# A row of indices, x of slot 0 turned third, the last slot outside the loops: one change to a gathered two-layer residual kernel

## The chip, the core and the metric

One core of a Trainium2 chip. The metric is the device time of one launch in microseconds (us). The kernel before took 804.54 us, the median of three runs (803.55 to 805.41). The profile that is read here comes from one more execution of it, which took 806.59 us; its span, from the first to the last instruction, is 804.9 us, so 1.7 us lie around the span.

## What is computed

128 samples x of 64 rows by 1024. Each sample has an index of a condition (0 to 15) and an index of an adapter (3 to 7). Every sample is multiplied by the 64x64 matrix of its condition, added to itself, and the result by the 1024x1024 matrix of its adapter, and added again:

```python
W = weights[condition];  x = x + jnp.einsum('bct,bcd->bdt', x, W)
w = weight[adapter_ids]; x = x + jnp.einsum('bsi,boi->bso', x, w)
```

The kernel adds the identity to both kinds of matrices, so that each layer is one product. It turns the order round: z = x times the adapter matrix first, then y = the condition matrix times z.

## The kernel before, in words

**Slots.** The samples are sorted on the chip by adapter, and two samples of the same adapter (2 x 64 = 128 rows) make a slot; 66 slots here, of which 62 hold two samples (a pair) and four hold one. A table (`table`, `table_i`) says for each slot its samples, conditions, adapter group and how many chunks of the next adapter's matrix are made ready in it. One DMA moves the table into one partition (`slot_row`, semaphore `table_moved`), VectorE finishes two of its columns (L864, L867), and `table_ready` says that it can be used. `look` (L203 to L209) loads fields of a slot into registers of an engine.

**One slot.** SyncE (SP) issues eight DMAs for its x (`load_x`, L389 to L400) and four for a chunk (128 rows) of the next matrix, if one is due (`load_chunks`, L402 to L422). VectorE (DVE) turns chunk and x, ScalarE (ACT) writes the upper part of the numbers (`w_hi`, `xt_hi`), and GpSimd (POOL) the rest (`w_lo`, `xt_lo`), since the products run in a shorter format: a pair's z is 8 tiles x 3 products (hi by hi, hi by lo, lo by hi) for each of its two halves of 512 columns, 48 matmuls in all (`sum_z`). ACT and DVE copy z out of PSUM in two parts (`keep_z_hi`, `keep_z_lo`), TensorE (PE) makes y in four matmuls (`sum_y`), and ACT and DVE bring the two halves of y together (`begin_y`, `finish_y`), after which it is stored. PE works in this order: first half of z of slot s, y of slot s-1, second half of z of slot s. On DVE, a slot is: turn a chunk if there is one, z of the first half, y of the slot before, turn x, z of the second half, strictly in that order.

**The start.** Slot 0 is made in another way. Two DMAs bring the indices, one per partition. DVE makes a table `member` of samples by adapters, PE counts it (L456, L457), and DVE finds the first adapter in use (`first_row`, L706), which SP needs for loading the eight chunks of the first matrix (`load_first`). DVE then ranks the samples (up to `hot`, L735), PE gathers the table's rows (L460, L461), and DVE ends the table (L743 to L768). Its first row gives the two samples of slot 0 (`first_samples_i`, L751). Here nine turns are made on PE in the order `TURN_ORDER`: chunks 0 to 5, x of slot 0, chunks 6 and 7, each of them eight transposes against the identity into one of three pairs of PSUM banks. Each turn i is copied out by ACT (`keep_first_hi(i)`) and by DVE (`keep_first_lo(i)`), both in the order of the turns; a turn needs the bank pair that the third last one left. Chunks 6 and 7 go where chunks 0 and 1 were, so their DMAs wait for these turns. POOL adds the identity to each chunk when it has landed (L283); between chunks 5 and 6 it makes the list of groups (L292 to L306). Slot 0's z waits for `FOR_FIRST_HALF` = 7 turns' copies.

**Queues around the start.** On SP: the indices, the condition weights, a wait for `first_known`, chunks 0 to 5, a wait for `samples_made`, x of slot 0, chunks 6 and 7, a wait for `table_ready`, x of slot 1, waits for `groups_ready` and for all turns, then x of slot 2, a chunk, x of slot 3, a chunk, and so on. On DVE: the index work, the sum of condition weights and identity (L738), the table, turns 0 to 5's `lo`, the two operations that end the table (L864, L867), then the `lo` of x, 6 and 7.

**The end.** The loops run over pairs of slots from slot 2 on, slots 0 and 1 standing ahead of them. After the last slot, ACT stores the y of the slot before (L670), PE makes the last y, and ACT and DVE finish it; the last store is issued in four pieces by SP and ACT (`store_last`). DVE turns one more x that nobody uses before it takes the last half of z (L818).

Of the kernel before, what the change touches and what calls it, by code (L numbers as in the profile page):

```python
# [5 lines left out]
P = 128  # L6
# [12 lines left out]
def conditional_residual_kernel(nc, x, cond_ids, adapter_ids, cond_w, adapter_w, out):  # L19
# [36 lines left out]
    with ExitStack() as ctx:  # L56
# [44 lines left out]
        ids = sb("ids", [P, 2])  # L101
        wrap = sb("wrap", [P, 2])
# [29 lines left out]
        countdown = sb("countdown", [1, NAD])  # L132
        countdown_used = sb("countdown_used", [1, NAD])
        first_from_end = sb("first_from_end", [1, 1])
# [12 lines left out]

        ids_loaded = sem("ids_loaded")
# [45 lines left out]
        TURNED_AHEAD, STORED_AHEAD = 2, 16  # L194
# [8 lines left out]
        def look(eng, s, *fields):  # L203
# [5 lines left out]
            return values  # L209

# [25 lines left out]
        def store_last(eng, k, pairs_past):  # L236

            s = 2 * pairs_past + 1
            *samples, stores = look(eng, s, SAMPLE_A, SAMPLE_B, STORES)
            rows = slice(k * C, (k + 1) * C)  # L240
            to = out_rows[bass.ds(samples[k] * C, C), :]
            with eng.If(stores > k):
                for n in range(NH):
                    eng.wait_ge(y_made, PER_Y * (2 * pairs_past + 1) + 2 * n + 1 + k)
                    eng.dma_start(to[:, n * HALF:(n + 1) * HALF], y[1][rows, n * HALF:(n + 1) * HALF]
                                  ).then_inc(last_stored, 16)
# [6 lines left out]
        MEMBER_STEP = 5  # L253
# [103 lines left out]
        def _(sp):  # L357
            for h in range(2):
                sp.sem_inc(y_stored[h], STORED_AHEAD)
            with nc.allow_non_contiguous_dma(reason="one index per partition"):  # L360
                sp.dma_start(ids_i[:, 0:1], adapter_ids.rearrange("(b u) -> b u", u=1)).then_inc(ids_loaded, 16)
                sp.dma_start(ids_i[:, 1:2], cond_ids.rearrange("(b u) -> b u", u=1)).then_inc(ids_loaded, 16)
# [13 lines left out]
            for c in range(6):  # L376
                load_first(c)
# [53 lines left out]

            sp.wait_ge(groups_ready, 1)
# [9 lines left out]
            store_last(sp, 0, pairs_past)  # L442
# [9 lines left out]
        def _(pe):  # L452
# [32 lines left out]
            def sum_z(h, n, buf, pair):  # L485


                for t in range(KT):
# [8 lines left out]
                mm.then_inc(z_summed, 1)  # L497

            def sum_y(s, pair):

                for n in range(NH):
# [7 lines left out]
            def slot(j, h, before, second=False):  # L509
# [11 lines left out]
                def y_before(pair):  # L521
                    if not second:
                        pe.wait_ge(y_made, PER_Y * before)
# [3 lines left out]
                for_both(stores_before, y_before)  # L527
                for_both(stores, lambda pair: sum_z(h, 1, buf, pair))

            for i in range(len(TURN_ORDER)):  # L530
                turn_first(i)

            pe.wait_ge(table_ready, 1)
            stores, = look(pe, 0, STORES)
# [5 lines left out]
            def second_half(pair):  # L540
# [4 lines left out]
            for_both(stores, second_half)  # L545
# [6 lines left out]
            stores, = look(pe, 2 * pairs_past + 1, STORES)  # L552

            def y_last(pair):
                pe.wait_ge(y_made, PER_Y * (2 * pairs_past + 1))
                sum_y(2 * pairs_past + 1, pair)

            for_both(stores, y_last)

        @block.scalar  # L560
        def _(act):

            act.wait_ge(consts_made, CONSTS)
# [353 lines left out]
```

## Time and profile before

| what | number |
|---|---|
| median of three runs | 804.54 us |
| the profiled execution, its span | 806.59 us, 804.9 us |
| TensorE busy, VectorE, ScalarE, GpSimd | 97%, 74%, 57%, 31% of the span |
| first matmul of slot 0's z | 29.33 us after the start |
| end of the last matmul of z | 794.8 us |
| mean granted TensorE clock | 0.997 |

The busy share of TensorE is a share of time in which a matmul was under way; since matmuls overlap, their pace is read from start to start. "Idle before" in brackets is the time that an engine stood still before the row, with what ended it. A row with x8 joins eight instructions that followed each other. A letter q behind an engine (SPq, ACTq) is its instruction queue, where DMAs are issued.

### The profile page before, as it was taken

What the parts mean: (1) busy time and instruction counts of PE and PEld (TensorE: products, weight loads), DVE (VectorE), ACT (ScalarE), POOL (GpSimd) and SP (SyncE); (2) the same over time, 40 slices, a digit from 0 to 9 for tenths busy, and PEclk for the clock granted to TensorE, in tenths of its full rate; (3) what the DMA queues carried; (4) which work ended last, traced back from release to release, by engine and by line L of the source; (5) the groups of instructions that cost most, each with busy time, mean ns of one, the idle gap of its engine ahead of it and who ended that gap; (6) DMA issues with size and microseconds to landing.
All of it is one profiled execution on the core that took longest, in us unless ns stands there. A gap on an engine that the chain in (4) does not pass through costs nothing.

```text
span 804.9 us, 19306 instructions
## 1 busy us (share of the span) xinstructions
PE 781.7 (97%) x3448; PEld 645.3 (80%) x3449; DVE 593.2 (74%) x700; ACT 457.9 (57%) x771; POOL 249.6 (31%) x156
## 2 busy tenths in 40 slices
PE   4899999999999999999999999999999999999995
PEld 4778788888888888888888888888888888888884
DVE  6668988778887677788876788887576756765665
ACT  2446657565665465656655576565554554555554
POOL 1224453235434202354341233543122122112210
PEclk9999999999999999999999999999999999999998
DMA  6434553444343324443432445433332233233223
GB/s 194 121 104 127 150 147 106 134 136 148 118 125 104 92 64 135 138 143 112 136 104 82 129 121 151 143 99 97 104 96 75 77 104 100 62 99 104 75 82 78
DMA packets 73953, 90.89 MB, mean 113 GB/s; under 512 B 13780, under 2 KB 64468, under 8 KB 73940
## 3 DMA queue, kind: packets, MB, share of 16 engines
q1 hardware_dynamic: 63616, 57.45, 23.7%
q10 hardware_dynamic: 10324, 33.30, 14.9%
q8 instruction: 4, 0.07, 0.0%
q14 instruction: 9, 0.07, 0.0%
HBM read 57.15 MB, written 33.55 MB: 113 GB/s over the span
## 4 chain that ended last, share of the span: by engine, by line
PE 89%; DMA 4%; SPq 3%; issue 2%; DVE 1%; ACTq 0%; DVEq 0%; POOL 0%; ACT 0%; POOLq 0%
PE first_ps L493 14%; PE first_ps L494 14%; PE z_ps L493 14%; PE z_ps L494 14%; PE z_ps L496 13%; PE first_ps L496 13%; PE y_ps L505 7%; DMA w_nat<-in_L_cond_weight_dram 2%; DMA y<-in_L_cond_weight_dram 1%; SPq L398 1%; SPq L415 1%; SPq L206 0%; SPq L373 0%; DVE w_turned L803 0%; DMA ids_i<-in_itok_B_dram 0%
## 5 line engine op out<-in xcount | busy, mean ns | idle before, releaser
L316 POOL TENSOR_TENSOR xt_lo<-x_turned,xt_hi 128x1024 fp32r<-128x1024 f32 x61 | 146.7, 2405 | 257.9 <-ACT xt_hi L585 256.7
L493 PE MATMUL z_ps<-w_hi,xt_hi 128*128 (+1 forms) x528 | 205.8, 390 | 0.0
L493 PE MATMUL first_ps<-w_hi,xt_hi 128*128 x528 | 205.6, 389 | 0.1
L494 PE MATMUL z_ps<-w_lo,xt_hi 128*128 (+1 forms) x528 | 205.4, 389 | 0.0
L494 PE MATMUL first_ps<-w_lo,xt_hi 128*128 x528 | 205.4, 389 | 0.0
L834 DVE TENSOR_TENSOR y<-y_ps,y 64x512 f32<-64x512 f32 x256 | 176.0, 689 | 34.7 <-ACT y L603 28.7
L496 PE MATMUL z_ps<-w_hi,xt_lo 128*128 (+1 forms) x512 | 199.2, 389 | 0.0
L496 PE MATMUL first_ps<-w_hi,xt_lo 128*128 x480 | 186.8, 389 | 0.0
L603 ACT ACTIVATE y<-y_ps 64x512 f32<-64x512 f32 x256 | 151.5, 593 | 11.7 <-issue 2.9
L590 ACT ACTIVATE z_parts<-first_ps 64x512 fp32r<-64x512 f32 x132 | 78.4, 594 | 129.7 <-PE y_ps L505 98.3
L590 ACT ACTIVATE z_parts<-z_ps 64x512 fp32r<-64x512 f32 x132 | 78.4, 594 | 127.8 <-PE y_ps L505 94.7
L818 DVE STREAM_TRANSPOSE x_turned<-x_in 128x1024 f32<-128x1024 f32 x67 | 144.2, 2152 | 4.2 <-DMA x_in<-in_x_dram 2.3
L826 DVE TENSOR_TENSOR z_parts<-first_ps,z_parts 64x512 fp32r<-64x512 f32 x132 | 90.9, 689 | 73.9 <-ACT z_parts L590 70.6
L826 DVE TENSOR_TENSOR z_parts<-z_ps,z_parts 64x512 fp32r<-64x512 f32 x132 | 90.9, 689 | 73.0 <-ACT z_parts L590 69.9
L333 POOL TENSOR_TENSOR w_lo<-w_turned,w_hi x32 | 77.3, 2414 | 195.3 <-ACT w_hi L581 195.3
L493 PEld LDWEIGHTS z_ps<-w_hi,xt_hi 128*128 128x128 f32 x528 | 99.1, 188 | 21.4 <-issue 0.8
L493 PEld LDWEIGHTS first_ps<-w_hi,xt_hi 128*128 128x128 f32 x528 | 99.1, 188 | 21.3 <-issue 0.8
L494 PEld LDWEIGHTS first_ps<-w_lo,xt_hi 128*128 128x128 f32 x528 | 99.1, 188 | 20.5
L494 PEld LDWEIGHTS z_ps<-w_lo,xt_hi 128*128 128x128 f32 x528 | 99.1, 188 | 20.4
L496 PEld LDWEIGHTS z_ps<-w_hi,xt_lo 128*128 128x128 f32 x512 | 96.1, 188 | 20.0
L496 PEld LDWEIGHTS first_ps<-w_hi,xt_lo 128*128 128x128 f32 x480 | 90.1, 188 | 18.7
L585 ACT ACTIVATE xt_hi<-x_turned 128x1024 fp32r<-128x1024 f32 x66 | 70.1, 1062 | 50.0 <-DVE x_turned L818 49.9
(117 smaller groups left out, 353.5 us busy)
## 6 DMA issues: line engine op xcount, KB each, us to landing
x_in<-in_x_dram SPq DMA_DIRECT2D x536, 64.0 KB, 2.6
out_dram<-y ACTq DMA_DIRECT2D x126, 256.0 KB, 3.6
w_nat<-in_L_cond_weight_dram SPq DMA_DIRECT2D x128, 128.0 KB
w_nat<-in_L_cond_weight_dram SPq DMA_DIRECT2D x4, 512.0 KB, 8.1
w_turned<-in_L_cond_weight_dram SPq DMA_DIRECT2D x2, 512.0 KB, 7.4
y<-in_L_cond_weight_dram SPq DMA_DIRECT2D x2, 512.0 KB, 10.8
x_turned<-in_L_cond_weights_dram SPq DMA_DIRECT2D x2, 256.0 KB, 3.8
x_in<-in_x_dram SPq DMA_DIRECT2D x2, 256.0 KB, 9.8
```

What stands on the lines that cost most here:

```text
L316: nc.gpsimd.tensor_tensor(xt_lo[h][:], x_turned[h][:], xt_hi[h][:].bitcast(F32), ALU.subtract).then_inc(xt_lo_made, 1)
L333: nc.gpsimd.tensor_tensor(of_chunk(w_lo, k), turned(k), of_chunk(w_hi, k).bitcast(F32), ALU.subtract).then_inc(chunk_lo_made, 1)
L493: nc.tensor.matmul(to, xt_hi[h][:, t, :], whi, start=(t == 0), stop=False)
L494: mm = nc.tensor.matmul(to, xt_hi[h][:, t, :], wlo, start=False, stop=last and not pair)
L496: mm = nc.tensor.matmul(to, xt_lo[h][:, t, :], whi, start=False, stop=last)
L505: mm = nc.tensor.matmul(y_ps[n][k if pair else 0][:], w0_parts[:, k], z_parts[:, n, k], start=pair or k == 0, stop=pair or k == 1)
L585: nc.scalar.activation(xt_hi[h][:], x_turned[h][:], ACT.Copy).then_inc(xt_hi_made, 1)
L590: nc.scalar.activation(z_parts[rows_of(k), n, k], z_banks[h][n][rows_of(k)], ACT.Copy).then_inc(z_hi_made, 1)
L603: nc.scalar.activation(y[h][rows_of(k), n * HALF:(n + 1) * HALF], y_ps[n][k][rows_of(1 - k)], ACT.Copy).then_inc(y_begun, count)
L818: nc.vector.transpose(x_turned[h][:].rearrange("p t (b m) -> p b t m", m=BLOCK), x_in[h][:].rearrange("p (b m t) -> p b t m", b=BLOCKS, m= ...
L826: nc.vector.tensor_tensor(z_parts[rows_of(1 - k), n, k], z_banks[h][n][rows_of(k)], z_parts[rows_of(k), n, k].bitcast(F32), ALU.subtract). ...
L834: nc.vector.tensor_tensor(own, y_ps[n][k][rows_of(k)], own, ALU.add).then_inc(y_made, count)
```

## The change

The change does six things. (1) The adapter indices are also loaded as one row into one partition, by the first DMA on SP, and DVE takes the first adapter (a minimum over the row) and the places of the first two samples of it from that row, without PE; the loads of one index per partition move to ACT's queue. (2) x of slot 0 is issued behind chunks 0 and 1 and turned third; `FOR_FIRST_HALF` becomes 5. (3) PE gathers the table's rows behind turn 0, and DVE takes `lo` of turn 0 ahead of the rest of the table. (4) The condition weights' sum (L738) moves on DVE ahead of the last `lo`, their upper part on ACT behind all turns; the table's last two operations move behind all `lo`. (5) SP waits only for `table_moved` before x of slot 1, and for `table_ready` after it; PE and DVE read slot 0's number of samples from `table_i`. (6) The loops start with slot 1, the last slot stands behind them with its first y made in the middle of its second half of z and finished in pieces, and the unused turn of x at the end is gone; SP stores the y of the last slot but one.

The diff, cut to its core, first the turn order and the names:

```diff
-        TURN_ORDER = [0, 1, 2, 3, 4, 5, X0, 6, 7]
+        TURN_ORDER = [0, 1, X0, 2, 3, 4, 5, 6, 7]
-        FOR_FIRST_HALF = 7
+        FOR_FIRST_HALF = 5
+        ids_row_i = x_in[1][0:1, 0:B].bitcast(I32)
+        ids_row, wrap_row, wrapped_row, clipped_row, place_row, of_first, after_one = [
+            x_in[1][0:1, k * B:(k + 1) * B] for k in range(1, 8)]
...
+        def look_first_stores(eng):
+            return eng.value_load(table_i[0:1, STORES:STORES + 1], min_val=0, max_val=2)
```

On SP:

```diff
-                sp.dma_start(ids_i[:, 0:1], adapter_ids.rearrange("(b u) -> b u", u=1)).then_inc(ids_loaded, 16)
-                sp.dma_start(ids_i[:, 1:2], cond_ids.rearrange("(b u) -> b u", u=1)).then_inc(ids_loaded, 16)
+            sp.dma_start(ids_row_i, adapter_ids.rearrange("(u b) -> u b", u=1)).then_inc(ids_row_loaded, 16)
...
-            for c in range(6):
+            for c in range(2):
                 load_first(c)
             sp.wait_ge(samples_made, 1)
...
-            for c in range(6, CHUNKS_PER_GROUP):
+            for c in range(2, CHUNKS_PER_GROUP):
                 load_first(c)
-            sp.wait_ge(table_ready, 1)
+            sp.wait_ge(table_moved, 16)
...
             load_x(1, 1)
+            sp.wait_ge(table_ready, 1)
             sp.wait_ge(groups_ready, 1)
...
-            store_last(sp, 0, pairs_past)
+            store_y(sp, 2 * pairs_past, 0)
+            sample, _, stores = look(sp, 2 * pairs_past + 1, SAMPLE_A, STORES)
+            store_last(sp, 0, pairs_past, sample, stores)
```

On PE:

```diff
-            pe.wait_ge(hot_made, 1)
-            nc.tensor.matmul(firsts_ps, hot[0], vals[:], start=True, stop=True)
-            nc.tensor.matmul(seconds_ps, hot[1], vals[:], start=True, stop=True).then_inc(gathered, 1)
...
+            turn_first(0)
+            pe.wait_ge(hot_made, 1)
+            nc.tensor.matmul(firsts_ps, hot[0], vals[:], start=True, stop=True)
+            nc.tensor.matmul(seconds_ps, hot[1], vals[:], start=True, stop=True).then_inc(gathered, 1)
+            for i in range(1, len(TURN_ORDER)):
                 turn_first(i)
...
-            slot(0, 1, 0, second=True)
             pairs_past = look_pairs_past(pe)
             with pe.Fori(0, pairs_past) as i:
-                slot(i + 1, 0, 2 * i + 1)
-                slot(i + 1, 1, 2 * i + 2)
+                _, stores, buf = slot(i, 1, 2 * i)
+                second_half(1, stores, buf)
+                _, stores, buf = slot(i + 1, 0, 2 * i + 1)
+                second_half(0, stores, buf)
+            s, stores, buf = slot(pairs_past, 1, 2 * pairs_past)
+            def last_half(pair):
+                sum_z(1, 1, buf, pair, range(0, KT // 2))
+                pe.wait_ge(y_made, PER_Y * (2 * pairs_past) + (2 + MADE_AHEAD))
+                sum_y(s, pair, (0,))
+                sum_z(1, 1, buf, pair, range(KT // 2, KT))
+                pe.wait_ge(y_made, PER_Y * (2 * pairs_past) + (PER_Y + MADE_AHEAD))
+                sum_y(s, pair, (1,))
```

On ACT:

```diff
+                act.dma_start(ids_i[:, 0:1], adapter_ids.rearrange("(b u) -> b u", u=1)).then_inc(ids_loaded, 16)
+                act.dma_start(ids_i[:, 1:2], cond_ids.rearrange("(b u) -> b u", u=1)).then_inc(ids_loaded, 16)
             act.wait_ge(consts_made, CONSTS)
-            act.wait_ge(w0_with_1, 1)
-            nc.scalar.activation(w0_all[:, :, 0], w0_nat, ACT.Copy).then_inc(w0_hi_made, 1)
+            nc.scalar.activation(warmed[:], ones[:, 0:1], ACT.Copy)
...
+            def last_half(pair):
+                across(s, 1, 0, pair)
+                keep_z_hi(s, 1, 1)
+                across(s, 1, 1, pair)
```

On DVE:

```diff
+            dve.wait_ge(ids_row_loaded, 16)
+            row_link(nc.vector.tensor_copy(ids_row, ids_row_i))
+            row_link(nc.vector.tensor_scalar(wrap_row, ids_row_i, 0.0, float(NAD), ALU.is_lt, ALU.mult))
+            row_link(nc.vector.tensor_tensor(wrapped_row, ids_row, wrap_row, ALU.add))
+            row_link(nc.vector.tensor_scalar(clipped_row, wrapped_row, 0.0, float(NAD - 1), ALU.max, ALU.min))
+            row_link(nc.vector.tensor_reduce(first_id[:], clipped_row, AX_X, ALU.min))
             dve.wait_ge(ids_loaded, 32)
...
+            nc.vector.tensor_copy(first_row[:], first_id[:]).then_inc(first_known, 1)
...
+            row_link(nc.vector.tensor_reduce(places[:, 0:1], of_first, AX_X, ALU.min))
+            row_link(nc.vector.scalar_tensor_tensor(out=after_one, in0=of_first, scalar=places[:, 0:1],
+                                                    in1=of_first, op0=ALU.is_gt, op1=ALU.mult))
+            row_link(nc.vector.tensor_reduce(second_place[:], after_one, AX_X, ALU.min))
...
+            nc.vector.tensor_scalar(first_samples_i[:], places[:], 2.0 * B, None, ALU.add).then_inc(samples_made, 1)
             dve.wait_ge(counted, 1)
...
-            dve.wait_ge(w0_loaded, 2 * 16)
-            nc.vector.tensor_tensor(w0_nat, w0_nat,
-                                    two_ident[:].rearrange("p (n d) -> p n d", n=1).to_broadcast([P, NCOND, C]),
-                                    ALU.add).then_inc(w0_with_1, 1)
+            keep_first_lo(0)
             dve.wait_ge(gathered, 1)
...
-            for i in range(TURN_OF[X0]):
+            for i in range(1, TURN_OF[X0]):
                 keep_first_lo(i)
+            keep_x0_lo(TURN_OF[X0])
+            for i in range(TURN_OF[X0] + 1, len(TURN_ORDER) - 1):
+                keep_first_lo(i)
+            dve.wait_ge(w0_loaded, 2 * 16)
+            nc.vector.tensor_tensor(w0_nat, w0_nat,
+                                    two_ident[:].rearrange("p (n d) -> p n d", n=1).to_broadcast([P, NCOND, C]),
+                                    ALU.add).then_inc(w0_with_1, 1)
+            keep_first_lo(len(TURN_ORDER) - 1)
             dve.wait_ge(table_moved, 16)
...
             dve.wait_ge(table_ready, 1)
-            keep_x0_lo(TURN_OF[X0])
-            for i in range(TURN_OF[X0] + 1, len(TURN_ORDER)):
-                keep_first_lo(i)
...
+            def last_half(pair):
+                add(s, 1, 0, pair)
+                keep_z_lo(s, 1, 1)
+                add(s, 1, 1, pair)
```

## Rows read from the trace of the kernel before

**Rows 1.** Busy time by stretch: us, busy us of each engine (instructions), granted clock, DMA share, GB/s.

```profile
29.33:84.18 54.85, 54.09 (x235) 42.99 (x233) 39.46 (x40) 27.74 (x46) 18.50 (x11) 1.00 0.38 115
84.18:794.80 710.62, 710.61 (x3134) 588.22 (x3134) 528.92 (x577) 415.29 (x700) 224.55 (x120) 1.00 0.38 110
```

**Rows 2.** Chain of waits that ended last, in order of time: start, us, what.

```profile
26.27 0.23 DVE slot_row L867
...
31.72 0.48 SPq L206
...
33.43 0.32 SPq L398
...
84.18 0.49 PE y_ps L505
```

**Rows 3.** Timeline of the start, index work: start, us, engine, line, operation [idle before].

```profile
3.75 0.17 DVE L687 CAST ids<-ids_i 128x2 f32<-128x2 int32 x1 [3.64 <-DMA ids_i<-in_itok_B_dram]
...
6.52 0.17 DVE L703 TENSOR_SCALAR cnt<-z_ps 128x8 f32<-128x8 f32 x1 [1.25 <-PE z_ps L457]
...
7.09 0.14 DVE L706 TENSOR_SCALAR first_row<-first_from_end 1x1 int32<-1x1 f32 x1
...
8.27 0.92 SPq L373 DMA_DIRECT2D w_nat<-in_L_cond_weight_dram  x2
...
10.24 0.28 DVE L735 TENSOR_SCALAR x_turned<-x_turned,pos 128x128 f32<-128x128 f32 x1
...
11.63 0.17 DVE L743 COPY got<-z_ps 128x5 f32<-128x5 f32 x1
...
13.53 1.23 SPq L384 DMA_DIRECT2D x_in<-in_x_dram  x2
...
14.18 0.17 DVE L768 CAST table_i<-table 128x9 int32<-128x9 f32 x1
...
14.38 1.40 ACTq L654 DMA_DIRECT2D slot_row<-table_i  x1
...
15.83 1.08 ACT L573 ACTIVATE w_hi<-y_ps 128x512 fp32r<-128x512 f32 x2 [0.77 <-PE y_ps L474]
```

**Rows 4.** Timeline of the start, weights and turns, same columns.

```profile
10.44 1.22 DVE L738 TENSOR_TENSOR x_turned<-x_turned,two_ident 128x1024 f32<-128x1024 f32 x1
...
11.73 0.45 POOL L283 TENSOR_TENSOR w_nat<-w_nat,ident 128x128 f32<-128x128 f32 x1 [9.26 <-DMA w_nat<-in_L_cond_weight_dram]
...
12.24 1.97 PE L474 MATMUL first_ps<-ident,w_nat 128*128 128x128 f32 x8 [0.64 <-POOL w_nat L283]
...
27.17 2.41 PE L474 MATMUL y_ps<-ident,w_nat 128*128 128x128 f32 x16 [0.26 <-POOL w_nat L283]
...
27.90 0.46 POOL L283 TENSOR_TENSOR w_nat<-w_nat,ident 128x128 f32<-128x128 f32 x1 [0.79 <-DMA w_nat<-in_L_cond_weight_dram]
...
28.55 1.94 DVE L778 TENSOR_TENSOR w_lo<-y_ps,w_hi 128x512 fp32r<-128x512 f32 x3
```

**Rows 5.** PE and DMA by stretch: us, PE busy (matmuls), granted clock, DMA share, GB/s.

```profile
16.00:18.00 2.00, 0.96 (x5) 1.00 1.03 414
...
22.00:24.00 2.00, 0.94 (x8) 1.00 0.98 197
```

**Rows 6.** Timeline of the end on DVE, ACT and PE, columns as in rows 3.

```profile
791.57 2.85 DVE L834 TENSOR_TENSOR y<-y_ps,y 64x512 f32<-64x512 f32 x4 [0.35 <-ACT y L603]
794.46 2.10 DVE L818 STREAM_TRANSPOSE x_turned<-x_in 128x1024 f32<-128x1024 f32 x1
...
799.32 2.85 DVE L834 TENSOR_TENSOR y<-y_ps,y 64x512 f32<-64x512 f32 x4 [1.32 <-ACT y L603]
...
795.00 1.21 ACT L590 ACTIVATE z_parts<-first_ps 64x512 fp32r<-64x512 f32 x2 [1.61 <-PE first_ps L496]
...
798.70 2.44 ACT L603 ACTIVATE y<-y_ps 64x512 f32<-64x512 f32 x4 [2.49 <-PE y_ps L505]
...
797.33 0.50 PE L505 MATMUL y_ps<-z_parts,w_parts 128*128 128x512 f32 x1 [1.91 <-DVE z_parts L826]
```

More of the change, by code:

```diff
@@ L359, in _ @@
                 sp.sem_inc(y_stored[h], STORED_AHEAD)
-            with nc.allow_non_contiguous_dma(reason="one index per partition"):
-                sp.dma_start(ids_i[:, 0:1], adapter_ids.rearrange("(b u) -> b u", u=1)).then_inc(ids_loaded, 16)
-                sp.dma_start(ids_i[:, 1:2], cond_ids.rearrange("(b u) -> b u", u=1)).then_inc(ids_loaded, 16)
+            sp.dma_start(ids_row_i, adapter_ids.rearrange("(u b) -> u b", u=1)).then_inc(ids_row_loaded, 16)
+            with nc.allow_non_contiguous_dma(reason="rows of one condition"):
                 for lo in (0, C):
@@ L483, in for_both, with sum_z @@
                     work(False)
-            def sum_z(h, n, buf, pair):
-                for t in range(KT):
+            def sum_z(h, n, buf, pair, tiles=range(KT)):
+                for t in tiles:
                     whi = w_hi[:, bass.ds(buf, 1), t, n * HALF:(n + 1) * HALF].rearrange("p a o -> p (a o)")
@@ L496, in sum_z, with sum_y @@
                         mm = nc.tensor.matmul(to, xt_lo[h][:, t, :], whi, start=False, stop=last)
-                mm.then_inc(z_summed, 1)
-            def sum_y(s, pair):
-                for n in range(NH):
+                if last:
+                    mm.then_inc(z_summed, 1)
+            def sum_y(s, pair, halves=range(NH)):
+                for n in halves:
                     for k in range(2):
@@ L507, in sum_y, with slot @@
                         mm.then_inc(y_summed, 1)
-            def slot(j, h, before, second=False):
+            def slot(j, h, before):
                 s = 2 * j + h
@@ L521, in y_before @@
                 def y_before(pair):
-                    if not second:
-                        pe.wait_ge(y_made, PER_Y * before)
+                    pe.wait_ge(y_made, PER_Y * before + MADE_AHEAD)
                     sum_y(before, pair)
@@ new lines, in _, with row_link, row_linked @@
+            row_chain = [0]
+            def row_link(ins):
+                row_chain[0] += 1
+                ins.then_inc(row_step, 1)
+            def row_linked():
+                dve.wait_ge(row_step, row_chain[0])
+            dve.wait_ge(consts_made, CONSTS)
+            nc.vector.tensor_scalar(col2, col_i[:], 2.0, None, ALU.mult)
+            row_link(nc.vector.tensor_scalar(place_row, col_i[0:1], -2.0 * B, None, ALU.add))
+            link(nc.vector.tensor_copy(row[:], row_i[:]))
+            link(nc.vector.tensor_copy(col[:], col_i[:]))
@@ L827, in keep_z_lo, with add @@
                                             z_parts[rows_of(k), n, k].bitcast(F32), ALU.subtract).then_inc(z_lo_made, 1)
+            def add(s, h, n, pair):
+                for k in range(2 if pair else 1):
+                    dve.wait_ge(y_begun, PER_Y * s + (2 * n + k + 1 if pair else 2 * n + 2))
+                    own = y[h][rows_of(k), n * HALF:(n + 1) * HALF]
+                    nc.vector.tensor_tensor(own, y_ps[n][k][rows_of(k)], own, ALU.add).then_inc(y_made, 1 if pair else 2)
             def finish_y(s, h):
[L831 to L834 removed]
                 stores, = look(dve, s, STORES)
@@ L838, in finish_y @@
                     for n in range(NH):
-                        for k in range(2):
-                            add(k, n, 2 * n + k + 1, 1)
+                        add(s, h, n, True)
                 with dve.Else():
                     for n in range(NH):
-                        add(0, n, 2 * n + 2, 2)
+                        add(s, h, n, False)
             def turn_chunks(s):
```

189 lines of the change are left out of this document (107 added, 82 removed).

## The prediction, made blind

> **What bounds the kernel now.** I read the busy time by stretch first. From 84.18 to 794.80 us TensorE (PE) is busy for 710.61 of 710.62 us: 3134 matmuls, one each 0.2267 us, and no wait at all [rows 1]. Nothing in the change removes a matmul, so these 711 us stay, and only the stretch ahead of 84 us and the last 10 us can move. Next I read the chain of waits for the first stretch [rows 2]. It does not run through PE. It leaves VectorE (DVE) at 26.27 + 0.23 = 26.50, where the table's last column is written, goes down SyncE's queue (x of slot 1, a lookup at 31.72, x of slot 2 from 33.43, chunks and more x) and comes back to PE only at 84.18, in y of slot 3. PE had its first matmul of z at 29.33, behind the turns, and from there to 84.18 it had 9 half sums of 24 and 15 matmuls of y to start: 231 x 0.2267 = 52.4 us of 54.85. So it stood still for 2.5 us in all, waiting for what SyncE brings. **The first stretch is worth what it does to SyncE's x of slot 2, not what it does to PE's start**, as long as PE starts no later than it does relative to that. Last I read the timeline of the start, for what sets 26.50, and that of the end [rows 3, 4, 6].
>
> **The index row.** Now the indices come at 3.75, the first adapter is known at 7.09 + 0.14 = 7.23, and the first chunk is issued at 8.27, 1.04 later [rows 3]. The row's DMA stands first on SyncE, one issue earlier than the pair that ended at 3.75; I take 3.2, by when DVE has done the four constant operations ahead of it. Then five operations follow each other (sign, add, clip, minimum, cast). No row shows a minimum over 128 elements; the nearest are dependent small ones, 0.19 from start to start (6.52 to 7.09 is three steps), and a 128-wide one of 0.28 [rows 3]. That makes 4.2 to 4.7; I take 4.4, as the widths are small. The first chunk goes out at 5.45: 2.8 us sooner. The per-partition indices are needed by about 4.1 and now come from ScalarE's queue, which is idle then: nothing, and one for one if they land later.
>
> **x of slot 0 moved up.** Its two DMAs wait for the samples, which DVE finds from the row in some twelve more operations, at about 6.7 (bounds 6.2 to 7.7). SyncE issues chunks 0 and 1 until 6.5, then x at about 7.7 (1.04 behind its wait, as the first chunk), and with 1.3 for the two of them (13.53, 1.23 [rows 3]) chunk 2 at 9.0. The 1.05 MB of chunks 0 and 1 keep the DMA engines at work until then: 1.05 MB at 414 GB/s are 2.5 us [rows 5], from about 7.0 to 9.5, and x is behind them. So the move costs nothing, unless the samples come after 8.5; from there each us is lost. With the same transfers in line, all landings come 2.8 sooner: chunk 0 at 8.9 instead of 11.73, chunk 7 at 25.1 instead of 27.90 [rows 4]. PE ends the turns then at 26.5, or 27.6 if GpSimd's list of groups, which stands between chunks 5 and 6 on its queue, holds the last two additions. PE makes all nine turns ahead of z, so that slot 0's first half needs only five of them changes nothing.
>
> **The table, moved back.** The gather now stands behind turn 0. Turn 0 is 9.4 to 11.4 (1.97 us [rows 4]), the gather takes 1.1 (10.52 to 11.63 [rows 3]), and DVE has `lo` of turn 0 until 12.75. So the table begins at 12.75 instead of 11.63, takes 2.5 (2.7 now, less two small steps), and is ready at 15.3 instead of 14.35. On ScalarE its DMA stands ahead of turn 1's copy, and it holds that queue for 1.40: 14.38 to 15.78, the next copy at 15.83 [rows 3]. I carry this over: turn 1 is copied from 16.75, DVE's `lo` of it starts at 17.4. DVE then has, in this order, eight more `lo` at 1.29 (0.647 a half [rows 4]), one lookup of some 0.5 (SyncE's at 31.72 takes 0.48 [rows 2]), the condition weights' sum of 1.22 [rows 4], which now stands here and was hidden before, and the table's last two operations, 0.5: 17.4 + 10.3 + 0.5 + 1.2 + 0.5 = **29.9**. By the landings alone it would be 25.1 + 3.2 + 0.5 = 28.8 (27.90 to the end of the last `lo`, 28.55 + 4 x 0.647, is 3.2 now). DVE's queue decides, and `table_ready` comes at 29.9 instead of 26.50, later by 3.4.
>
> **SyncE's queue.** What stood behind that wait was x of slot 1, 26.50 to 31.72, 5.2 us [rows 2]. It now waits for the table's move only, about 18, and is over by 23. Behind `table_ready` stay the lookups from 31.72 to 33.43, 1.7 [rows 2]. So x of slot 2 goes out at 29.9 + 0.1 + 1.7 = 31.7 or 31.8 instead of 33.43: **1.6 us sooner**. What follows is the same instructions as now, so y of slot 3 comes 1.6 sooner too, and with it all the rest. PE, 1.7 to 2.8 sooner, isn't late. Bounds: 3.0, if ScalarE's DMA doesn't hold the copy (28.5); 0, if `table_ready` slips by another 1.6.
>
> **Loops.** Loops begin one slot sooner, the same work in the same order on each engine. DVE is busy for 529 and ScalarE for 415 of 711 us, and PE waits for neither [rows 1]: nothing. If the cover went, the price would be the loop's own jump, 31 times.
>
> **The end.** Now: the last matmul of z ends about 795.0 and ScalarE copies z in 1.21, but DVE is in the unused turn of x until 796.56, so PE waits 1.91 until 797.33 with y's second half, and behind it stand four copies from 798.70 and four additions from 799.32, ending at 802.17; from there to the end of the span it is 2.7 [rows 6]. After: 12 of the last 24 matmuls are over at 792.1; PE then waits for two additions of the y before, 791.57 + 2 x 0.71 = 793.0, so 0.95 is lost; y's first half costs 0.45 here, and z ends at 796.4. ScalarE's copies of z end at 797.65, DVE's part behind the second of them at 798.45 (0.71, as an addition), y at 799.0 (0.50), then two copies (0.6 each), 800.3, and the last addition, 801.1. With 2.7 behind it: 803.8 instead of 804.9, **1.1 less**. Bounds: 2.0 if PE needn't wait, 0.3 if lookups fall into the chain. The store that SyncE takes over is issued by 796 and covered.
>
> **Sum.** 1.6 + 1.1 = 2.7 from the profiled 806.59: 803.9. That execution is 2.05 above the median of the runs; I take the difference over to the median: 804.54 - 2.7 = **801.8**.
>
> **A rule weighed.** PE's waits ahead of y grow, as it starts 0.1 to 1.2 further ahead of SyncE: 2.5 becomes 2.6 to 3.7 us, over two or three y. In the rows the longest wait ahead of a y is 1.91 at the end, and the matmul after it took 0.50 [rows 6]; early transposes go at 1.97 for eight, late ones at 2.41 for sixteen [rows 4], while the granted clock reads 1.00 between them [rows 5]. The Trainium skill, "TensorE: Matmul & The Clock Gate", section "Why this matters for your kernels", warns that an idle gap between bursts puts the engine back to half its clock, which speaks against this change. By the row the wait costs only itself; by that rule the forecast would become rival E.
>
> **The rivals.** *B: the lead arrives whole.* If DVE's queue isn't the bound, x of slot 2 comes 2.8 sooner: 804.54 - 2.8 - 1.1 = 800.6. For it: ScalarE's hold of 1.40 may not recur. Against: the 1.22 and the lookup are in the line. *C: the start gains nothing.* `table_ready` at 31.5, x of slot 2 as late as now, only the end gained: 803.4. For it: the typical run is 2 us below the profiled one, and if that is faster transfers in the start of before (414 against 197 GB/s [rows 5]), before has part of this lead already. *D: slower.* The transfers are the bound and run at 197 GB/s throughout: 4.72 MB are 24 us, chunk 7 lands at 31.0, `table_ready` is 34.7, x of slot 2 at 36.5, 3.1 later; less the 1.1, 806.5. It turns into a loss from `table_ready` at 32.6. Against it: 414 GB/s in the same stretch. *E: a half sum at half pace* behind a wait, 24 x 0.2267 = 5.4 more: 807.2; against it, the rows of this wait today.
>
> **How the numbers follow.** Forecast 0.50 (its own range 800.6 to 803.2), B 0.17, C 0.24, D 0.06, E 0.03. A measurement of this kernel tells 0.2%, 1.6 us, from no change, so faster is below 802.9: 0.45 of the forecast's half and B, 0.62. Same: the rest of it, C and a little of D, 0.30; slower 0.08. The range 800.0 to 804.2 leaves out the lower end of B, the upper of C, and D and E.
>
> **What would show it.** Right: first chunk issued near 5.5; `table_i` near 15.3, later than now; turn 1's copy right behind the table's DMA; `table_ready` near 30 behind DVE's last `lo`; x of slot 2 near 31.8; y of slot 3 near 82.5 with waits for `z_parts` still ahead of it; the last addition about 5 us behind z's end. Wrong: `table_ready` under 28.5 or over 32, no wait of PE ahead of y of slot 3 (then PE's start decides), or waits in the loop.

## The result, and the profile after

| | before | after |
|---|---|---|
| median | 805.70 us (six runs, 803.55 to 807.70) | **802.09 us** (six runs, 801.83 to 803.42) |
| the profiled execution, its span | 806.59, 804.9 us | 801.83, 800.1 us |

The ratio is 0.9956, its 95% interval 0.9939 to 0.9972: faster by 3.6 us, between 2.3 and 4.9. The forecast was 801.8, with 2.7 to be gained.

The busy time by stretch of the kernel after, from the first matmul of z to y of slot 3, to the last matmul of z, to the end (columns as in [rows 1]):

```profile
24.93:80.23 55.30, 54.05 (x232) 43.43 (x233) 42.14 (x46) 28.32 (x47) 18.67 (x11) 1.00 0.38 113
80.23:792.55 712.32, 711.01 (x3135) 587.70 (x3134) 530.00 (x578) 414.44 (x702) 224.59 (x119) 1.00 0.37 110
792.55:800.10 7.55, 1.16 (x3) 0.37 (x2) 2.75 (x4) 2.37 (x4) 0.00 (x0) 0.74 0.49 120
```

As before, the middle has no wait but one, of 1.3 us in the last slot, which is new. So the gain lies at the two ends. The chain of waits of the kernel after, in the first stretch (start, us, what), answers to [rows 2]:

```profile
5.67 3.19 DMA w_nat<-in_L_cond_weight_dram
...
15.42 1.41 ACTq L682
16.87 0.61 ACT w_hi L620
17.50 0.69 DVE w_lo L735
...
29.17 0.48 SPq L214
...
30.88 0.32 SPq L428
...
55.18 0.70 DVE z_parts L902
56.02 0.47 PE y_ps L535
```

It still avoids TensorE (PE): from the first chunk through ScalarE's queue with the table's DMA, VectorE's low parts, the finished table, to x of slot 2 at 30.88 on SyncE. It was 33.43 [rows 2]. The chain comes back to PE in y of slot 1 and not in y of slot 3. The links that the prediction had put numbers on, in the timeline of VectorE (DVE) of the kernel after:

```profile
17.50 1.29 DVE L735 TENSOR_TENSOR w_lo<-y_ps,w_hi 128x512 fp32r<-128x512 f32 x2 [2.00 <-ACT w_hi L620]
19.00 1.29 DVE L863 TENSOR_TENSOR xt_lo<-y_ps,xt_hi 128x512 fp32r<-128x512 f32 x2 [0.20 <-ACT xt_hi L620]
20.20 1.28 DVE L735 TENSOR_TENSOR w_lo<-first_ps,w_hi 128x512 fp32r<-128x512 f32 x2
21.40 2.47 DVE L735 TENSOR_TENSOR w_lo<-y_ps,w_hi 128x512 fp32r<-128x512 f32 x4
...
26.18 1.21 DVE L944 TENSOR_TENSOR x_turned<-x_turned,two_ident 128x1024 f32<-128x1024 f32 x1
27.31 1.28 DVE L735 TENSOR_TENSOR w_lo<-y_ps,w_hi 128x512 fp32r<-128x512 f32 x2
28.51 0.27 DVE L950 TENSOR_TENSOR slot_row<-slot_row 1x69 int32<-1x69 int32 x1
28.82 0.22 DVE L953 COPY slot_row<-slot_row 1x70 int32<-1x70 int32 x1
```

DVE stands still for 2.00 until ScalarE's copy of turn 1, which the table's DMA held. The table is ready at 28.82 + 0.22 = 29.04. The timeline of TensorE, two rows that answer to [rows 4], and the first matmul of z:

```profile
18.34 1.22 PE L503 MATMUL y_ps<-ident,w_turned 128*128 128x128 f32 x8 [1.97 <-DVE w_lo L735]
...
24.93 0.49 PE L522 MATMUL z_ps<-w_hi,xt_hi 128*128 128x512 f32 x1 [0.29 <-issue]
```

PE too waits 1.97 in the turns, for DVE's low part of turn 1. Its z starts 4.4 sooner than before (29.33 [rows 1]), but that is not what the whole time gets, as the experiments show.

### The profile page after: what moved, and what is told of

Same layout as the page of the kernel before. It is cut to its first block, busy times and chain, and to the rows that moved or that the text cites. A ratio compares the mean times of both kernels' runs of the same rounds, so it can differ in the third digit from the quotient of the medians.

```text
span 800.1 us, 19241 instructions
## 1 busy us (share of the span) xinstructions
PE 780.0 (97%) x3448; PEld 644.1 (80%) x3449; DVE 593.5 (74%) x708; ACT 455.8 (57%) x772; POOL 249.7 (31%) x156
## 4 chain that ended last, share of the span: by engine, by line
PE 92%; DVE 3%; issue 1%; DMA 1%; SPq 1%; ACT 0%; ACTq 0%; POOL 0%; DVEq 0%; POOLq 0%
PE first_ps L522 14%; PE first_ps L523 14%; PE z_ps L522 14%; PE z_ps L523 14%; PE z_ps L525 14%; PE first_ps L525 13%; PE y_ps L535 7%; DMA w_nat<-in_L_cond_weight_dram 1%; DVE w_lo L735 1%; SPq L428 0%; DVE y L909 0%; SPq L445 0%; DVE z_parts L902 0%; DVE x_turned L894 0%; PE first_ps L503 0%
## 5 line engine op out<-in xcount | busy, mean ns | idle before, releaser
L894 DVE STREAM_TRANSPOSE x_turned<-x_in 128x1024 f32<-128x1024 f32 x66 | 142.4, 2157 | 2.8 <-DMA x_in<-in_x_dram 0.9
```

The source lines that it names most:

```text
L894: nc.vector.transpose(x_turned[h][:].rearrange("p t (b m) -> p b t m", m=BLOCK), x_in[h][:].rearrange("p (b m t) -> p b t m", b=BLOCKS, m= ...
```

## The experiments

All kernels of this section carry one addition to how a slot's fields are loaded, told with the first of them. Times are medians; in brackets stand the ratio to the kernel before on the same chip and its 95% interval. "The base" is the changed kernel with that addition, timed on two chips, where the kernel before took 805.98 and 805.91 us. Experiments 2 and 4 ran on the first of these chips, 3 and 8 on the second, and 5 to 7 on a third, where the kernel before took 805.16. For 5 and 7 the kernel of experiment 6 (802.99 us) is therefore the nearer base: it has the same end, and its x of slot 2 goes out 0.3 us ahead of the base's.

**1. The base, and the kernel before with the same addition.**

```diff
+            if fields[0] == CHUNKS_BEFORE:
+                return values[0] & 1023, values[1]
+            if fields[-1] == GROUP:
+                return values[0], values[1] & 63
             return values
```

> The changed kernel, with one addition that every kernel of these experiments carries: the looked-up number of the first chunk and of the group is cut to its low bits (an AND on a register, once a slot and engine). If that costs nothing, the time is that of the changed kernel, 0.9956 of the kernel before, and the trace has the first matmul of z at 24.9, the table ready at 29.0, x of slot 2 issued at 30.9. If register work ahead of a slot counts, the time is higher by up to some 0.1 us for each of the 116 slots' worth of waits, and PE has waits at the starts of slots. It also tells whether the start's transfers move as fast again as in the changed kernel's first trace (chunk 7's addition at 21.3).

> The same kernel as after_again, once more, as the base for the others of this set on one chip. Expected 802.5 to 803.9, as there (802.64 to 803.93), and the first matmul of z at 25.0, the table ready at 29.1. If the 1.3 us by which after_again lies above the changed kernel (802.09) came from that chip and not from the AND on the registers, it is near 802.1 here.

> The kernel before with the same AND, timed. If the AND costs both kernels alike (1.3 us in after_again), this is near 807.1 and the changed kernel with it (803.4) is 3.7 less; if only the changed kernel pays for it, this is near 805.7. The stretch of slow transfers (193 to 218 GB/s from 18 to 24 us) should be there a third time.

> The kernel before with the same addition. Its first trace had a stretch, from 18 us on, in which the DMA engines moved 197 to 218 GB/s, and POOL's addition of chunk 7 stood at 27.9. If that stretch belongs to the kernel's order of transfers, it is there again and chunk 7's addition is within 0.5 us of 27.9; if it belongs to that one execution, chunk 7's addition stands near 25 here and the first matmul of z near 27, with the time lower by about 2 us.

The base took 803.40 and 803.34 us (0.9964, 0.9951 to 0.9977; 0.9973, 0.9962 to 0.9984), the kernel before with the addition 806.17 against 805.91 without it (1.0004, 0.9993 to 1.0015). So no cost of the addition shows in the kernel before; the changed kernel without it was 1.3 lower, in a set of its own, with intervals that overlap. The traces show where some of it lies: near 49 us TensorE waits 1.32 and 0.47 us for GpSimd's low part of x in the two traces of the base, and not at all in the kernel after. Why stays open. (The expectation's 0.1 us and 116 slots come from no row; the kernel has 66 slots.) The single profiled time of the kernel before with it was 807.95. The stretch of slow transfers was there in all three traces of this order: 218, 195 and 216 GB/s from 18 to 20 us.

**2. VectorE's sum into its gap.** This moves the finished table and leaves PE's start.

```diff
+            dve.wait_ge(w0_loaded, 2 * 16)
+            nc.vector.tensor_tensor(w0_nat, w0_nat, ...).then_inc(w0_with_1, 1)
             for i in range(1, TURN_OF[X0]):
                 keep_first_lo(i)
...
-            dve.wait_ge(w0_loaded, 2 * 16)
-            nc.vector.tensor_tensor(w0_nat, w0_nat, ...).then_inc(w0_with_1, 1)
             keep_first_lo(len(TURN_ORDER) - 1)
```

> VectorE's sum on the condition weights (1.21 us, now at 26.2, between the low parts of the last two turns) goes ahead of its first low part, into the 2.0 us in which it has nothing to do (15.5 to 17.5). The first low part stays at 17.5, TensorE's first matmul of z at 24.9; the table is ready at 27.8 and not at 29.0, x of slot 2 is issued near 29.7. If the worth of the start is set by x of slot 2, as the prediction has it, the time falls by 1.2; if it is set by TensorE's start, the time stays (within 0.2).

802.11 us (0.9950, 0.9938 to 0.9962): 1.3 less than the base. DVE's timeline of this kernel:

```profile
15.50 1.21 DVE L943 TENSOR_TENSOR x_turned<-x_turned,two_ident 128x1024 f32<-128x1024 f32 x1
17.57 1.29 DVE L739 TENSOR_TENSOR w_lo<-y_ps,w_hi 128x512 fp32r<-128x512 f32 x2 [0.87 <-ACT w_hi L624]
...
27.76 0.22 DVE L957 COPY slot_row<-slot_row 1x70 int32<-1x70 int32 x1
```

The table is ready 1.1 sooner, x of slot 2 goes out at 29.93 (31.03 in the base), and PE's first matmul of z stays at 25.01. PE's start didn't move, so the gain came with the table.

**3. SyncE waits for the finished table again**, ahead of x of slot 1.

```diff
-            sp.wait_ge(table_moved, 16)
+            sp.wait_ge(table_ready, 1)
...
             load_x(1, 1)
-            sp.wait_ge(table_ready, 1)
```

> One part of the change undone: SyncE waits for the finished table ahead of x of slot 1, as in the kernel before, and not only for its move. The table stays ready at 29.1. The prediction's claim is that the later table costs nothing because x of slot 1 no longer stands behind it. If so, x of slot 1 (5.2 us of issues and a lookup) now goes out from 29.2, x of slot 2 near 36, 5 us later than in after_again, and the time rises by 4 to 5.2: 807.4 to 808.6. Rival, that TensorE's start or its own pace decides the first slots: rise under 2.

808.30 us (1.0038, 1.0026 to 1.0050), 5.0 above the base, with PE's first matmul of z at 25.03 once more and x of slot 2 5.1 later:

```profile
36.18 0.32 SPq L432 DMA_DIRECT2D x_in<-in_x_dram  x1
```

The queue is priced as claimed. This kernel also shows what a long wait does to the clock. TensorE by stretch (us, busy, granted clock, DMA share, GB/s), then its timeline:

```profile
40.00:42.00 2.00, 0.17 (x1) 0.50 0.33 84
42.00:44.00 2.00, 2.00 (x5) 0.50 0.05 16
44.00:46.00 2.00, 2.00 (x7) 0.58 0.24 75
46.00:48.00 2.00, 2.00 (x10) 1.00 0.40 126
```

```profile
41.84 0.79 PE L525 MATMUL first_ps<-w_hi,xt_hi 128*128 x1 [5.65 <-POOL xt_lo L351]
42.42 0.63 PE L526 MATMUL first_ps<-w_lo,xt_hi 128*128 x1
...
45.77 0.39 PE L525 MATMUL first_ps<-w_hi,xt_hi 128*128 x1
```

Behind 5.65 us of idle time the granted clock is 0.50, 1.2 instead of 2.4 GHz, and nine matmuls take 45.77 - 41.84 = 3.93 us instead of 9 x 0.2267 = 2.04.

**4. The lead of the first chunk undone**, x of slot 0 still third.

```diff
+            sp.wait_ge(samples_made, 1)
+            _, first_samples = nc.values_load_multi_w_load_instructions(...)
             for c in range(2):
                 load_first(c)
-            sp.wait_ge(samples_made, 1)
-            _, first_samples = nc.values_load_multi_w_load_instructions(...)
```

> The lead of the first chunk undone: SyncE waits for the samples of slot 0 ahead of the first two chunks, so they are issued near 8.0 and not at 5.7; the order of transfers and of turns stays. Theory Q, that ScalarE's queue sets the start (the table's DMA holds it until 16.8, the copy of turn 1 and VectorE's low parts follow, and TensorE's turns follow these): copy of turn 1 still near 16.9, table ready near 29.0, x of slot 2 near 30.9; only chunk 7's addition goes from 21.3 to 23.6, and TensorE's first matmul of z from 24.9 to near 26.2. The time then rises by 0 if x of slot 2 is what counts, and by 1.2 if TensorE's start counts. Theory L, that the landings set the start: each turn, the table's end and the first matmul of z come 2.3 later, and the time rises by 2.3.

805.71 us (0.9993, 0.9982 to 1.0004), 2.3 above the base. The first chunk was issued at 7.91, and everything came 2.3 later, the table's DMA too (17.76): PE makes turn 0 ahead of the gather, so the table hangs on chunk 0's landing, which theory Q had overlooked. It therefore doesn't tell the two theories apart; it prices the lead at its whole 2.3. It does tell PE's start from x of slot 2: against the kernel before (805.98 us here), PE's first matmul of z is 2.05 sooner (27.28 and 29.33), x of slot 2 only 0.1 (33.33 and 33.43), and the time 0.3.

**5. ScalarE's copies of turns 1 and 2 ahead of the table's DMA.**

```diff
             keep_first_hi(0)
+            keep_first_hi(1)
+            keep_first_hi(2)
             act.wait_ge(table_made, 1)
             act.dma_start(slot_row[:, 1:LOOKED_UP + 1, :], table_i[0:LOOKED_UP]).then_inc(table_moved, 16)
-            for i in range(1, len(TURN_ORDER)):
+            for i in range(3, len(TURN_ORDER)):
```

> ScalarE takes its copies of turns 1 and 2 (chunk 1 and x of slot 0) ahead of the table's DMA. In after_again the DMA's wait for the table (15.4) and its 1.41 on the queue hold the copy of turn 1 until 16.9, though TensorE had turn 1 done near 14.0. Expected: copy of turn 1 near 14, VectorE's first low part behind the table at 15.5 and not 17.5, its idle 2.0 gone, table ready near 27.0, TensorE's first matmul of z near 23.5, the table's DMA near 16.0 to 16.5. If x of slot 2 decides, as sum_in_gap says: 1.6 to 2.0 less than after_again, 801.4 to 801.8. If the table's DMA, now 1 us later, holds x of slot 1 and this x of slot 2: less than 0.8 gained.

801.23 us (0.9947, 0.9932 to 0.9962), 2.1 to 2.2 below the base and 1.8 below experiment 6 on the same chip. ScalarE's and VectorE's timelines of this kernel:

```profile
13.32 1.23 ACT L624 ACTIVATE w_hi<-y_ps 128x512 fp32r<-128x512 f32 x2 [1.00 <-PE y_ps L507]
14.44 1.08 ACT L624 ACTIVATE xt_hi<-y_ps 128x512 fp32r<-128x512 f32 x2
15.64 1.41 ACTq L688 DMA_DIRECT2D slot_row<-table_i  x1
```

```profile
15.65 1.27 DVE L741 TENSOR_TENSOR w_lo<-y_ps,w_hi 128x512 fp32r<-128x512 f32 x2
...
26.66 0.22 DVE L959 COPY slot_row<-slot_row 1x70 int32<-1x70 int32 x1
```

DVE's gap of 2.00 is gone, and x of slot 2 goes out at 28.83. So the place of the table's DMA, with its wait for the table and its 1.41 on ScalarE's queue, is shown as a link that sets the table's end.

**6. x of slot 0 back in seventh place**, with the lead.

```diff
-        TURN_ORDER = [0, 1, X0, 2, 3, 4, 5, 6, 7]
+        TURN_ORDER = [0, 1, 2, 3, 4, 5, X0, 6, 7]
-        FOR_FIRST_HALF = 5
+        FOR_FIRST_HALF = 7
-            for c in range(2):
+            for c in range(6):
                 load_first(c)
...
-            for c in range(2, CHUNKS_PER_GROUP):
+            for c in range(6, CHUNKS_PER_GROUP):
                 load_first(c)
```

> x of slot 0 back in its old place: issued behind six chunks and turned seventh, all the rest as in after_again (803.4 us). In the kernel before, where x stands there too, the DMA engines moved 193 to 218 GB/s from 18 to 24 us in both traces; with x third they moved 384 to 416 until all was there, also where everything came 2.3 us later (no_lead). If x's place is what makes the slow stretch, it is here again from about 16 us on, and chunk 7's addition comes at 24 to 25 and not at 21.2. If it came from the time at which the transfers run, there is none here. VectorE's low parts and the sum end the table at 29.0 in either case as long as chunk 7 is added by 25.5, so the time is within 0.5 of after_again; with landings later than that, up to 1.5 slower.

802.99 us (0.9966, 0.9952 to 0.9980): no clear difference to the base (0.9964 and 0.9973). The transfers by stretch, of this kernel and of the kernel after:

```profile
12.00:16.00 4.00, 3.81 (x26) 1.00 1.03 401
16.00:18.00 2.00, 0.00 (x0) 1.00 1.04 211
18.00:20.00 2.00, 1.79 (x13) 1.00 0.99 299
```

```profile
8.00:12.00 4.00, 2.50 (x13) 1.00 1.04 310
12.00:16.00 4.00, 3.91 (x24) 1.00 1.01 390
16.00:18.00 2.00, 0.37 (x4) 1.00 1.04 416
```

With x seventh the slow stretch is there again, at a full DMA share, but shorter than before (218 to 197 GB/s from 18 to 24). No cost shows: DVE's queue still ends the table (28.61, 0.5 sooner than in the base), and x of slot 2 goes out at 30.74. But SyncE no longer waits for the table here. The chain of waits runs from the table's DMA, which landed 7.11 after its issue at 15.29, through x of slot 1, whose last DMA was issued at 28.39, just behind the table's end. What slows the transfers wasn't isolated.

**7. The last slot's interleaving undone; and y's first half made later.** The first undoes the order on three engines (PE's shown), the second moves the first y behind tiles 0 to 5.

```diff
-                sum_z(1, 1, buf, pair, range(0, KT // 2))
-                pe.wait_ge(y_made, PER_Y * (2 * pairs_past) + (2 + MADE_AHEAD))
-                sum_y(s, pair, (0,))
-                sum_z(1, 1, buf, pair, range(KT // 2, KT))
+                sum_z(1, 1, buf, pair)
                 pe.wait_ge(y_made, PER_Y * (2 * pairs_past) + (PER_Y + MADE_AHEAD))
-                sum_y(s, pair, (1,))
+                sum_y(s, pair)
```

```diff
-                sum_z(1, 1, buf, pair, range(0, KT // 2))
+                sum_z(1, 1, buf, pair, range(0, 6))
...
-                sum_z(1, 1, buf, pair, range(KT // 2, KT))
+                sum_z(1, 1, buf, pair, range(6, KT))
```

> The last slot's interleaving undone: PE makes the whole second half of z and then all four matmuls of y, ACT and DVE take z's second half ahead of both halves of y; the last slot stays outside the loops and the unused turn of x stays away. In the changed kernel PE waits 1.3 us ahead of y's first half and spends 0.45 on it, so that z ends 2.15 later than it would. Theory one, that the interleaving pays (the prediction's end): z ends 2.1 sooner, but the span ends 9 us or more behind it and not 7.6, so 0.3 to 1.1 slower than after_again. Theory two, that its wait gives back more than it brings: up to 1 faster.

> y's first half in the last slot is made behind tiles 0 to 5 of the second half of z, not behind tiles 0 to 3: six more matmuls (1.36 us) stand ahead of it. Theory: the additions of the y before are over by then, PE's wait of 1.33 ahead of y's first half goes, z ends 1.3 sooner, and the last additions come 0.7 to 1.1 sooner: 802.3 to 802.7. Rival: DVE's additions of y's first half then stand ahead of its part of z's last half and push that back by as much as z is sooner: same time as after_again, within 0.3.

801.26 us without it (0.9945, 0.9930 to 0.9961) and 801.78 with y later (0.9953, 0.9937 to 0.9968): 2.1 and 1.6 below the base, 1.7 and 1.2 below experiment 6 on the same chip. The ends, on PE and DVE, of the kernel after and of the one without interleaving; all count from y of the slot before the last (784.18, 786.01), where the two still run alike:

```profile
784.18 1.07 PE L535 MATMUL y_ps<-z_parts,w_parts 128*128 128x512 f32 x4
...
789.27 0.72 PE L535 MATMUL y_ps<-z_parts,w_parts 128*128 128x512 f32 x2 [1.30 <-DVE y L909]
...
792.33 0.39 PE L525 MATMUL first_ps<-w_hi,xt_lo 128*128 x1
794.12 0.49 PE L535 MATMUL y_ps<-z_parts,w_parts 128*128 128x512 f32 x1 [1.40 <-DVE z_parts L902]
...
787.63 2.85 DVE L909 TENSOR_TENSOR y<-y_ps,y 64x512 f32<-64x512 f32 x4 [0.67 <-ACT y L648]
...
796.00 1.41 DVE L909 TENSOR_TENSOR y<-y_ps,y 64x512 f32<-64x512 f32 x2 [1.22 <-ACT y L648]
```

```profile
786.01 1.07 PE L539 MATMUL y_ps<-z_parts,w_parts 128*128 128x512 f32 x4
...
792.13 0.39 PE L529 MATMUL first_ps<-w_hi,xt_lo 128*128 x1
792.56 0.73 PE L539 MATMUL y_ps<-z_parts,w_parts 128*128 128x512 f32 x2
793.92 0.49 PE L539 MATMUL y_ps<-z_parts,w_parts 128*128 128x512 f32 x1 [0.64 <-DVE z_parts L903]
...
794.62 2.85 DVE L910 TENSOR_TENSOR y<-y_ps,y 64x512 f32<-64x512 f32 x4
```

In the kernel before, y of that slot is this row:

```profile
788.45 1.07 PE L505 MATMUL y_ps<-z_parts,w_parts 128*128 128x512 f32 x4
```

To the last addition it is 797.41 - 784.18 = 13.23 us after, 797.47 - 786.01 = 11.46 without interleaving, and 11.97 with y later. Before it was 13.7: 788.45 to 802.17 [rows 6]. So the plain end (outside the loops, without the unused turn of x, one store moved to SyncE) is worth 2.3, and the interleaving gives 1.8 of it back. How the 2.3 splits among those three wasn't tested apart, but VectorE's 2.10 for the unused turn stood right ahead of the last part of z [rows 6]. With PE's wait of 1.30 for DVE's additions and y's first half in between, z ends 792.72 - 784.18 = 8.5 behind y of the slot before and not 792.52 - 786.01 = 6.5, while the work behind z's end gets shorter by 0.3 only (4.7 instead of 5.0). With y later PE's wait ahead of y's first half is gone, and 13.23 - 11.97 = 1.26 with it: the wait is most of what the interleaving costs.

**8. The three together**: no interleaving, the copies first, and the sum behind the table's last operation.

```diff
             dve.wait_ge(table_ready, 1)
+            dve.wait_ge(w0_loaded, 2 * 16)
+            nc.vector.tensor_tensor(w0_nat, w0_nat, ...).then_inc(w0_with_1, 1)
             dve.wait_ge(w0_hi_made, 1)
```

> Three edits together: the last slot's interleaving undone (801.26 alone), ScalarE's copies of turns 1 and 2 ahead of the table's DMA (801.23 alone), and VectorE's sum on the condition weights behind the table's last operation. Table ready near 25.5, x of slot 2 near 27.8 to 28.5, first matmul of z at 22.8, and the end 1.8 shorter. If the parts add up: 803.4 - 2.1 - 2.2 - 0.5 to 1.2, that is 797.9 to 798.6. If x of slot 1 (whose turn waits for the sum's low part) or the queue of SyncE ahead of the table now decides, the third brings nothing: near 799.1.

**799.60 us** (0.9923, 0.9909 to 0.9936), 3.7 below the base and lower than both kernels. The table was ready at 25.88, 1.0 sooner than with the copies alone, yet x of slot 2 went out at 29.12 and not 28.83: x of slot 1, which goes out from 22.53, behind the table's move, and whose last DMA went out at 26.76 (22.26 and 25.80 with the copies alone), now stands ahead of it. Most of that difference is one issue that held SyncE's queue for 1.01 us (at 25.07) and not 0.32; why isn't known. Against the base, x of slot 2 is 1.9 sooner and the end 1.9 shorter (11.46 and 13.4), which together are the 3.7. The third edit brought nothing that shows, and the next bound is SyncE's queue behind the table's move.

## Why the forecast held, and which steps did not

The traces side by side, in us. The last column is from x of slot 2 to y of slot 64 (the last but one), the kernel's whole middle:

| kernel | first z | table ready | x of slot 2 | y of slot 64 | from x to y | median |
|---|---|---|---|---|---|---|
| before | 29.33 | 26.50 | 33.43 | 788.45 | 755.0 | 805.70 |
| after | 24.93 | 29.04 | 30.88 | 784.18 | 753.3 | 802.09 |
| base (second) | 25.07 | 29.10 | 31.05 | 786.62 | 755.6 | 803.34 |
| sum into the gap | 25.01 | 27.98 | 29.93 | 784.87 | 754.9 | 802.11 |
| copies first | 22.78 | 26.88 | 28.83 | 783.27 | 754.4 | 801.23 |
| lead undone | 27.28 | 31.39 | 33.33 | 788.26 | 754.9 | 805.71 |
| SyncE waits | 25.03 | 29.10 | 36.18 | 790.52 | 754.3 | 808.30 |

**The first stretch is worth what it does to x of slot 2: shown.** Over the last five kernels x of slot 2 goes from 28.83 to 36.18, 7.35 us, and the time follows from 801.23 to 808.30, 7.07, while PE's start stays at 25.0 in three of them; experiment 4 shows the converse, PE's start 2.05 sooner without a gain to match. Rival B, the lead arriving whole, named the size of the first part better (2.55) than the forecast, but not its way: the lead is 2.60 (8.27 to 5.67), and the table was 2.5 later all the same.

**The table at 29.9: mis-sized by 0.9.** Its first links held: first chunk 5.67 (5.45), `table_i` 15.21 + 0.17 (15.3), turn 1's copy 16.87 (16.75), DVE's first low part 17.50 (17.4). Then the sum took each of eight `lo` at 1.29, the busy time of a pair of operations. From start to start a pair is 1.20 (20.20 to 21.40): the operations overlap in the rows. And the lookup of 0.5 on DVE lay beside the wait for ScalarE, where it cost 0.2. So x of slot 2 was 2.55 sooner and not 1.6. In the traces with the addition it is more: x of slot 2 of the order before goes out at 34.04 and 35.03, of the base at 31.03 and 31.05.

**x of slot 1: late by 3 us, without cost.** The sum let SyncE issue it from about 18, when the table is moved, and end by 23. In the kernel after SyncE waits 6.6 us for the table's move, issues x of slot 1 from 22.25 to 25.80 + 0.32 = 26.1, and then still waits 2.9 us for the finished table. Because the table was later still, the miss cost nothing; in experiments 6 and 8, where the table is ready sooner, x of slot 1 is what SyncE is busy with.

**"What follows is the same instructions as now": true to within 1.7 us, not to the row.** The column from x to y shows 753.3 in the profiled execution after and 754.3 to 755.6 in the others, so its pair of traces (755.0 and 753.3) shows 1.7 more than that step allows. Y of slot 3 was to come near 82.5 with waits ahead of it; it came at 79.38 without one, and the waits stood ahead of y of slot 1 (0.54 and 0.32). The prediction counted the absence of the wait at slot 3 as a sign that PE's start decides. That test was wrong: PE caught its wait two slots earlier, and experiments 2 and 3 show that x of slot 2 still decided.

**The end: 1.1 forecast, 0.5 measured** (13.7 to 13.23). The term that failed is PE's wait ahead of y's first half: 0.95 in the sum, 1.30 idle. Y's first half came 789.27 - 784.18 = 5.09 behind y of the slot before and not 793.0 - 788.45 = 4.55: DVE's additions start 3.45 behind that y (787.63 - 784.18) and not 3.12 (791.57 [rows 6] against 788.45), and PE starts 0.2 behind the second of them, for which the sum had nothing. The step behind it held: from z's end to the last addition 4.7, as said. What no step asked is whether the interleaving pays at all; it doesn't (experiment 7).

**The transfers.** Chunk 7 was to be added at 25.1; it was at 21.27, as the slow stretch of [rows 5] went. This moved nothing, since DVE's queue decides, as the working said. For x's place in the order no worth shows either (experiment 6).

**The sum.** By the two steps 2.55 + 0.5 = 3.05 against 2.7 forecast: two errors of opposite sign, 0.95 and 0.6, nearly met. The medians differ by 3.6, with 2.3 to 4.9 in the interval, and by 2.8 with the addition in both kernels (806.17 - 803.34); the two profiled spans differ by 4.8, which are these two steps and the 1.7 of the middle. That the time itself came so close, 802.09 against 801.8, is partly luck: the forecast counted from 804.54, the median of three runs, and with six runs the kernel before stands at 805.70, so the gain was 0.9 larger than forecast and the start of the count 1.2 higher.

**The rule weighed.** The waits of PE in the first slots stayed under 0.6 after, and the granted clock read 1.00 there; rival E didn't come. The Trainium skill, "TensorE: Matmul & The Clock Gate", section "Why this matters for your kernels", says that an idle gap between bursts, if it is long enough, puts the engine back to half its clock. By that rule the long wait of experiment 3 must be followed by half pace, and the trace agrees (0.50 behind 5.65 idle). The price in the rival, 5.4 for a whole half sum, was too high: in experiment 3 it was 3.93 - 2.04 = 1.9. But "by the row the wait costs only itself" doesn't hold for every wait of this length. In the turns PE waits 1.77 to 1.97 us in several of these kernels. Behind it the clock stayed at 1.00 in the kernel after, and read 0.50 in the second trace of the base and in those of experiment 3 and of the plain end, where eight transposes took up to 1.9 us and not 1.2. This is experiment 3's (the kernel after has 1.22 in both places):

```profile
18.39 1.94 PE L506 MATMUL y_ps<-ident,w_turned 128*128 128x128 f32 x8 [1.77 <-DVE w_lo L738]
20.13 1.85 PE L506 MATMUL y_ps<-ident,y 128*128 128x128 f32 x8
```

It cost little there: the first matmul of z came at 24.96 to 25.07 in these three and at 24.93 in the kernel after.

## What to carry to other kernels

Follow the chain of waits to the instruction that sets the end, and price a change of the start by when that instruction goes out: here each us on x of slot 2 was about a us of the whole, and 2 us on the first matmul alone (experiment 4 against the kernel before) were worth almost nothing. Price a row of queued operations from start to start, not by the busy time. Where a DMA is issued on an engine that also computes, ask what stands behind it: a DMA that waited for the table and then held ScalarE's queue for 1.41 us left VectorE idle for 2 us, and two copies put ahead of it won them back. And test a rearranged end against the plain one: the plain end gained 2.3, and interleaving gave 1.8 of it back. And keep the start of the count apart from the gain: a median of three runs was 1.2 us off.

## What the runs showed of the hardware that was not expected

The 16 DMA engines were busy throughout (share 1.06 to 1.12) and yet moved only 193 to 218 GB/s from 18 to 22 us in the kernel before's order, in all three traces of it, after 408 to 414 from 16 to 18; with x third the last chunks ran at 416 from 16 to 18 us and at 325 in the next two, at the end of which little was left. A low rate at a full share came wherever x of slot 0 moved, also early (310 GB/s from 8 to 12 after); that x is the cause is argued, not shown.

The granted clock of the same kernel differed between executions behind the same wait: in the turns, behind 1.96 us of idle time in both, it stayed at 1.00 in the first trace of the base and read 0.50 in the second.
